# One of four block loads per group moved from SP's queue to ACT's

### Which function is being tuned?

```python
def _L0_gnn_ref(H, row, col, num_nodes):
    norm = jnp.sqrt(jnp.sum(H * H, axis=1, keepdims=True))
    Hn = H / jnp.maximum(norm, EPS)
    scores = jnp.sum(Hn[row] * Hn[col], axis=1)
    m = jax.ops.segment_max(scores, row, num_segments=num_nodes)
    e = jnp.exp(scores - m[row])
    s = jax.ops.segment_sum(e, row, num_segments=num_nodes)
    attn = e / s[row]
    out = jax.ops.segment_sum(attn[:, None] * H[col], row, num_segments=num_nodes)
    return out
...
    x = _layernorm(x + _L0_gnn_ref(x, src, dst, 3125), axis=-1)
    x = _layernorm(x + _L1_gnn_ref(x, edge_index, edge_attr_32, ...), axis=-1)
    x = _layernorm(x + _L2_gnn_ref(x, L2_gnn_W, edge_weight, src, dst, edge_type_8), axis=-1)
    x = _layernorm(x + _L3_gnn_ref(x, edge_index, edge_weight1, ...), axis=-1)
```

### What does the change do?

SP now loads blocks 0 to 2 of each group. ACT loads block 3: it reads the address of that block, waits for the ring slot and issues the DMA, after the four squares (L1072) of a group and before the ReLU (L1078), three groups ahead of those in the order of groups. ACT loads the block of the first three groups before its loop. The semaphore that DVE waits on, and the bytes loaded, stay the same.

```diff
@@ SP
             def load_expo(g, slot):
                 v = nc.values_load_multi_w_load_instructions(
-                    code[0:1, ds(g.k * CODE + G, G)], engines=[mybir.EngineType.SP], ...
+                    code[0:1, ds(g.k * CODE + G, G - 1)], engines=[mybir.EngineType.SP], ...
                 wait_done(sp, Cells.weights, g, back=EXPO_RING)
                 sp.nop(nofuse=True)
-                for j in range(G):
+                for j in range(G - 1):
                     sp.dma_start(expo[:, slot, tile(j)], expo_all[ds(v[j], P * P)].rearrange("(p c) -> p c", c=P))\
                         .then_inc(s_expo[slot], 16)
@@ ACT
+            def last_block(g):
+                slot, _ = expo_slot(g)
+                at_block = act.value_load(code[0:1, ds(g.k * CODE + 2 * G - 1, 1)], min_val=0, max_val=(NT * NT - 1) * P * P)
+                wait_done(act, Cells.weights, g, back=EXPO_RING)
+                act.nop(nofuse=True)
+                act.dma_start(expo[:, slot, tile(G - 1)], expo_all[ds(at_block, P * P)].rearrange("(p c) -> p c", c=P))\
+                    .then_inc(s_expo[slot], 16)
+
             def cell_step(at):
                 if at(2):
                     distances(at(2))
+                if at(5):
+                    last_block(at(5))
                 if at(2):
                     sources(at(2))
+            for i in range(STAGE):
+                act.wait_ge(s_stored[i], 16 * len(range(i, CHUNKS, STAGE)))
             act.wait_ge(s_code, 1)
+            for c in range(3):
+                last_block(Group(c, c, 0))
```

More of the change, by code:

```diff
@@ L518, in gnn_kernel @@
         block = ctx.enter_context(nc.Block())
+        expo_all = t_edge0.rearrange("a b -> (a b)")[0:NPAD * NPAD]
         @block.gpsimd
@@ L612, in store_chunk @@
                              stage[:, n % STAGE, :].rearrange("p (s c) -> p s c", c=P)).then_inc(s_stored[n % STAGE], 16)
-            expo_all = t_edge0.rearrange("a b -> (a b)")[0:NPAD * NPAD]
             expo_blocks = expo_all.rearrange("(d s p c) -> d p s c", s=NT, p=P, c=P)
@@ L636, in load_expo @@
                 v = nc.values_load_multi_w_load_instructions(
-                    code[0:1, ds(g.k * CODE + G, G)], engines=[mybir.EngineType.SP], min_val=0, max_val=(NT * NT - 1) * P * P,
+                    code[0:1, ds(g.k * CODE + G, G - 1)], engines=[mybir.EngineType.SP], min_val=0, max_val=(NT * NT - 1) * P * P,
                     skip_runtime_bounds_check_because="the codes are clamped to the last block when they are written")[1]
```

### What did one profiled run look like?

One profiled execution on the slowest core, in us unless ns is written; L12 is line 12 of the kernel. 1 busy time (PEld: TensorE's weight loads), 2 busy tenths in 40 slices (PEclk: granted clock), 3 DMA queues, 4 the chain that ended last, 5 costly groups with the idle time before them and its releaser, 6 DMA issues.

```text
span 6449.1 us, 156680 instructions
## 1 busy us (share of the span) xinstructions
PE 4399.2 (68%) x34824; PEld 3745.4 (58%) x34843; DVE 4215.2 (65%) x13054; ACT 2652.1 (41%) x9049; POOL 4178.6 (65%) x4298
## 2 busy tenths in 40 slices
PE   2444677777866666665333333788888878888887
PEld 2223666667755555554333333677777767777776
DVE  7998566665566666655444333777777757777776
ACT  1323677777633333333111111444444434444443
POOL 0543677775057777763777777677777747777774
PEclk9776555555555555555555555555555555555555
DMA  3443344443312222222111112111111131111113
GB/s 122 114 117 88 99 106 108 109 108 104 97 36 41 41 40 41 40 32 53 26 26 26 26 26 26 27 26 26 26 26 26 26 22 26 26 26 26 26 26 22
DMA packets 618303, 328.89 MB, mean 51 GB/s; under 512 B 247912, under 2 KB 555168, under 8 KB 618203
## 3 DMA queue, kind: packets, MB, share of 16 engines
q1 hardware_dynamic: 481178, 198.31, 11.8%
q0 software_dynamic: 137024, 129.39, 11.8%
HBM read 245.12 MB, written 82.18 MB: 51 GB/s over the span
## 4 chain that ended last, share of the span: by engine, by line
POOL 24%; issue 23%; PE 16%; SPq 14%; DVE 12%; DMA 9%; ACT 1%; DVEq 1%; POOLq 0%; ACTq 0%
POOL xg L565 24%; SPq L642 10%; DMA xg<-conv_nodes,gidx 7%; PE PS L768 5%; PE PS L759 3%; SPq L636 2%; DVE qT_all L1483 2%; DVE qT_all L1484 2%; PE PS L979 2%; PE PS L749 1%; PE PS L791 1%; DMA xg<-relation_nodes,gidx 1%; PE PS L777 1%; SPq L602 1%; DVE big L1448 1%
## 5 line engine op out<-in xcount | busy, mean ns | idle before, releaser
L565 POOL DMA_INDIRECT xg<-conv_nodes,gidx x1808 | 1715.0, 949 | 650.7 <-issue 458.6
L548 POOL DMA_INDIRECT edges_by_destination<-row,slot_i x810 | 863.1, 1066 | 699.7 <-ACT slot_i L1046 473.3
L565 POOL DMA_INDIRECT xg<-source_part,gidx x832 | 807.4, 970 | 496.2 <-issue 252.4
L565 POOL DMA_INDIRECT xg<-relation_nodes,gidx x832 | 787.0, 946 | 365.6 <-issue 243.0
L876 PE MATMUL PS<-qT_all,xg 128*128 x3024 | 736.7, 425 | 303.4 <-DVE xg L1699 300.0
L876 PEld LDWEIGHTS PS<-qT_all,xg 128*128 128x128 f32 x3024 | 681.5, 331 | 358.2 <-issue 357.7
L768 PE MATMUL PS<-xg,sort_b 128*128 128x66 f32 x3616 | 879.3, 425 | 3.5 <-DVE sort_b L1874 3.5
L1792 DVE TENSOR_TENSOR OUT<-OUT,PS 128x65 f32 (+1 forms) x1664 | 370.1, 222 | 748.6 <-PE PS L979 532.8
L979 PE MATMUL PS<-xg,sort_b 128*128 128x64 f32 x1664 | 408.6, 427 | 646.7 <-DMA xg<-relation_nodes,gidx 384.0
L768 PEld LDWEIGHTS PS<-xg,sort_b 128*128 128x128 f32 x3616 | 812.4, 330 | 43.5 <-issue 30.4
L979 PEld LDWEIGHTS PS<-xg,sort_b 128*128 128x128 f32 x1664 | 370.5, 328 | 686.2 <-issue 644.2
(11 more groups left out here) (343 smaller groups left out, 8892.6 us busy)
## 6 DMA issues: line engine op xcount, KB each, us to landing
big<-edges_by_source SPq DMA_DIRECT2D x1512, 64.0 KB
edges_by_source<-sort_a SPq DMA_DIRECT2D x125, 320.0 KB, 2.9
xg<-conv_nodes,gidx POOLq DMA_INDIRECT x1808
edges_by_destination<-feat SPq DMA_DIRECT2D x1, 15688.0 KB, 44.5
rows<-edges_by_destination SPq DMA_DIRECT2D x208, 74.0 KB
xg<-source_part,gidx POOLq DMA_INDIRECT x832
xg<-relation_nodes,gidx POOLq DMA_INDIRECT x832
edges_by_destination<-row,slot_i POOLq DMA_INDIRECT x810
```

What stands on the lines that cost most here:

```text
L548: pool.indirect_dma_start(out=t_edge1[:, :], in_=row1[:, j, c * RF:(c + 1) * RF], in_offset=None, out_offset=bass.IndirectOffsetOnAxis(ap= ...
L565: pool.indirect_dma_start(out=xg[:, g.ring, j, cols], out_offset=None, in_=table[:, :], in_offset=bass.IndirectOffsetOnAxis(ap=gidx[:, g.r ...
```

### How fast was the old version?

| | |
|---|---|
| median of 3 runs | 6437.42 us (6435.28 to 6444.66) |
| profiled execution, its own time | 6450.91 us |
| profiled execution, span | 6449.1 us |
| first and last multiplication of the groups (L1699, x378) | 604.0 and 1767.0 us |
| PE, DVE, ACT, POOL busy, share of the span | 68%, 65%, 41%, 65% |
| TensorE clock granted between 603 and 1767 us | 0.50 of full |
| POOL busy, 1300 to 1500 us and 1600 to 1700 us | 143.63 us and 0.00 us |
| SP's block load (L642), median of 1512 | 333 ns |
| last packed piece of edge rows on ACT (L1046) | 1561.1 us |

### What was expected?

SP's queue bounds the stretch from 600 to 1767 us; after the change ACT's added work limits the gain. 0.7 us less in 42 packed rounds, about 30 us, nothing elsewhere, gives 6408 us, range 6345 to 6465.

### Did it help?

Run time went down by 0.93%.

The changed kernel takes 6378.99 us (median of 4 runs, 6377.44 to 6386.7) against 6438.91 us of the kernel before (4 runs beside them): a ratio of 0.9907, 95% interval 0.9894 to 0.992, 60 us less. Run again on another occasion it came out at 0.9923 (0.9903 to 0.9944). The profiled execution took 6379.06 us, with a span of 6377.2 us.

A forecast was written before the change was run, and what follows sets the result against it.

The forecast's parts named there:

- SP alone would allow about 18.2 us: Packed rounds: one block less per group takes 3.5 us off SP's queue, from about 21.7 us a round.
- 0.6 to 0.85 us more on ACT, 2.45 to 2.7 us a group: ACT's loop: address read 0.75 us plus DMA 0.50 us, 0.39 us of it alongside the last square; unhindered group 1.83 us.
- 21.0 us a packed round: Packed rounds with the change: 0.7 us less than about 21.7 us, for 42 rounds, about 30 us.
- near 2.5 us a group: The twelve unpacked rounds: they stay at this pace, so no gain is counted for them.
- SP's queue bounded the stretch at 0.50 us a block: From 600 to 1767 us: SP's queue sets the pace, starting a block every 0.50 us; DVE, PE and ACT wait.
- the rest of the kernel did not move: Later layers: untouched by the change.
- ACT's idling for attributes: ACT, 900 to 1700 us: 190.1 us idle, near 5 us a packed round, gives room for its new work.
- POOL's floor of 19 us a packed round: POOL in packed rounds: 15 scatters at 0.96 us and 0.30 us of issue set another floor.
- The other side: ACT's insertion costs 0.95 us a group; packed round 22.5 us, unpacked group 2.75 us, 6490 us; chance of slower 0.23.

### Why the time fell, and by twice the forecast

**Main cause.** SP's queue paced the stretch before the change and paces it after it. One of four block loads less takes 0.50 us off every group, 189 us in 378 groups. But SP's read of the addresses went from four words to three, and that read takes 672 ns where four words took 302 ns, 142 us more over all groups. Long issues became somewhat fewer (17 us less). What is left of it, about 65 us, is what the stretch of the groups became shorter (65 us), and the whole kernel gained 60 us, a ratio of 0.9907. The cause was shown from both sides: with three loads on SP and the read put back to four words the kernel took 0.9762 of the time before, and with four loads on SP and the read cut to three words it took 1.0145 of it (an edit that also spared SP about 25 us of address computation).

**"SP alone would allow about 18.2 us" a packed round: wrong.** A packed round is seven groups beside which edge rows are packed. The prediction took 3.5 us off it for seven loads and left the read at its old price, though the diff narrows it. The read costs 7 x 0.37 = 2.6 us more a round. Packed rounds went from 22.3 us (119 intervals of a third of a round, 655.5 to 1538.5 us) to 21.0 us (652.8 to 1486.5 us).

**"0.6 to 0.85 us more on ACT, 2.45 to 2.7 us a group": wrong, and it carried the forecast.** This was the price of ACT's new read and load, which were to set the pace. It was taken from a place in a later layer where ACT had nothing left to compute, and its lower end, 0.6 us, follows from no row (the terms given add up to 0.86 us). In the group loop the read and the load mostly go through ACT's queue while its four squares are still being computed: where nothing held ACT the changed kernel took 1.83 to 2.07 us a group, against 1.83 us before. With ACT's read and load left out altogether the kernel took 6375.9 us against 6384.07 us with them, no difference that can be told. The prediction had no term for the stop of 2.4 to 3.0 us at each of 19 returns of ACT's longer loop (0.2 us before); as SP set the pace, it does not show in the time. The room is not endless: a second read and wait on ACT, added to the kernel with the four-word read on SP, cost 0.32 us a group, 123 us in all, and with it a group took ACT 2.45 us where nothing was packed.

**"21.0 us a packed round", "near 2.5 us a group" unpacked: the first was met by luck.** 21.0 us is what was measured, but paced by SP, whose read had become slower, and not by ACT. The size of the gain was off because the round before was put at 21.7 us and was 22.3 us: 42 rounds at 1.24 us are 52 us, where the forecast had 42 at 0.7 us, 30 us. Unpacked groups were to give nothing and went from 2.58 to 2.46 us on SP's queue (median from one read to the next); the end of the stretch, behind the last packed piece, became 12 us shorter (205.9 to 194.1 us).

**Right.** SP's queue bounded the stretch at 0.50 us a block; the rest of the kernel did not move beyond the noise (7 us shorter in one trace of the changed kernel, 9 us longer in another); and ACT's idling for attributes was the room that took up what ACT was given (170.3 us to 70.5 us between 900 and 1500 us, and 136.2 us with ACT's part left out). Only its size was misread: 190.1 us between 900 us and the end of the packing at 1561 us are about 6 us a packed round and not 5. POOL's floor of 19 us a packed round was not reached: POOL comes near it only once SP reads four words, at 19.9 us a round.

**The other side.** The feared way to a slower kernel, 0.95 us more a group on ACT, did not come: even with the read and the wait on ACT doubled, and SP reading four words, the kernel took 0.9941 of the time before.

The Trainium skill, "DMA: Bandwidth & Descriptors", in "Rules for kernel authors", says that spreading DMAs over SP, ACT and GpSimd brings no bandwidth and only saves issue time on the sequencers. This agrees with the account above, where the gain is SP's issue time and the bytes are the same. The same page, in "Latency and other measured facts", puts the floor of a `tensor_load` at about 600 ns. Here one word took 278 ns on ACT and four words 302 ns on SP, and only three words took over 600 ns (672 ns), so the measurement differs and decides.

### What carries over to other kernels?

When a queue sets the pace, count every instruction in it that the edit changes, also those that look like they only get smaller: here a narrower read of addresses cost 0.37 us more and took back three quarters of the saving. Price work that is put on a second engine at the place where it will stand; under running activations a short read and an issue cost 0 to 0.24 us here, and the later place from which the price was taken had nothing to hide them under. Look also at the end of a loop that the edit makes longer: here ACT's stood still for 2.4 to 3.0 us at each return. Take the length of a round from the starts of one repeated row, not from a stretch divided by a guess of how many rounds it holds.

### What did the runs show of the hardware?

- A register read from SBUF took 278 ns for one word (ACT), 300 to 302 ns for four words (SP) and 672 to 676 ns for three words (SP), each a median. Reads of one and of four words elsewhere in the kernel before are as close together: 302 and 332 ns on PE, 305 and 343 ns on DVE. SP's reads and ACT's start at fixed places of rows of eight words; two words, other starts and three words on another engine were not tried, so whether the count or the alignment of the end matters is open.
- The issue of a block on SP takes 333 ns at the median and at times over 1 us. With three blocks on SP and one on ACT, the 1134 issues add up to 413.0 and 401.2 us (two traces) with the slow read and to 465.9 us with the fast one; 17 and 9 of them are over 1 us with the slow read, 60 with the fast one. Nearly all of the increase is in the first issue of a group. It is not the wait for a free ring slot: ahead of each of the 92 first issues over 0.45 us with the fast read, DVE's multiplication seven groups earlier had been over for 8.8 us or more. What holds these issues was not isolated; they are part of why the faster read did not bring its full 142 us.
- A longer loop on ACT stopped at its return. With 269 recorded instructions in a turn the stop was 0.2 us, with 370 it was 2.4 to 3.0 us, and the packets of one queue that loads instructions rose from 15 to 114 in the stretch. That the stop is a wait for instructions fits both numbers, but no run isolates it, nor the length at which it begins.
